# A recurrence's side work moved from GpSimd to ScalarE and VectorE, and a hinted loop head for the experts

**Profile.** How to read it: one execution, slowest core, us unless ns; L and a number is a source line. 1 busy time by engine, 2 the same in 40 slices (tenths; PEclk the granted TensorE clock), 3 DMA queues, 4 the chain that set the end, 5 groups by cost and what they waited for, 6 DMA issues and landing times. The chain is left out here.

```text
span 4020.4 us, 171163 instructions
## 1 busy us (share of the span) xinstructions
PE 3470.5 (86%) x69259; PEld 2448.5 (61%) x69259; DVE 2418.1 (60%) x8680; ACT 1466.0 (36%) x7176; POOL 600.8 (15%) x943
## 2 busy tenths in 40 slices
PE   7999999999999999999688811199999999999998
PEld 6888888888888888888444400144444444444444
DVE  6666666666666666666677769764655646455561
ACT  2444444444444444444466510132322323232230
POOL 2212222122221222212000000102011110201101
PEclk9999999999999999999899955599999999999999
DMA  2000000000000000000144400223122232312211
GB/s 78 9 9 9 8 9 9 9 9 8 9 9 9 9 8 9 9 9 8 56 143 143 138 24 0 79 87 84 56 74 66 64 92 83 85 56 74 66 50 21
DMA packets 118341, 178.64 MB, mean 44 GB/s; under 512 B 75321, under 2 KB 75321, under 8 KB 109378
## 3 DMA queue, kind: packets, MB, share of 16 engines
q1 hardware_dynamic: 99522, 126.51, 8.9%
q0 software_dynamic: 18688, 50.34, 6.0%
HBM read 126.47 MB, written 50.35 MB: 44 GB/s over the span
## 5 line engine op out<-in xcount | busy, mean ns | idle before, releaser
L481 PE MATMUL bank<-arena 128*128 128x32 f16 x49152 | 1426.4, 177 | 142.7 <-ACT arena L716 89.6
L481 PEld LDWEIGHTS bank<-arena 128*128 128x128 f16 x49152 | 1313.2, 96 | 270.1 <-ACT arena L716 182.9
L891 DVE TENSOR_TENSOR_SCAN bank<-arena 128x32 f32<-128x32 f32 x2048 | 551.6, 278 | 599.8 <-ACT arena L710 590.9
L710 ACT ACTIVATE arena<-bank 128x16 f32<-128x16 f32 x2048 | 380.7, 186 | 913.4 <-PE bank L481 913.4
L604 PE MATMUL bank<-arena 128*128 128x512 f16 x3072 | 668.8, 381 | 13.6 <-issue 13.6
L618 PE MATMUL bank<-arena 128*128 128x512 f16 x3072 | 675.7, 380 | 2.2 <-DVE arena L1338 2.2
L604 PEld LDWEIGHTS bank<-arena 128*128 128x128 f16 x3072 | 301.4, 98 | 380.3 <-issue 22.0
L618 PEld LDWEIGHTS bank<-arena 128*128 128x128 f16 x3072 | 299.0, 98 | 354.2 <-issue 4.6
L523 PE MATMUL bank<-arena 128*128 128x64 bf16 x10240 | 476.3, 195 | 0.0
L899 DVE TENSOR_TENSOR arena<-arena 128x16 f16<-128x16 f32 x2048 | 386.1, 189 | 135.7 <-ACT arena L721 25.4
L716 ACT ACTIVATE arena<-bank 128x16 f16<-128x16 f32 x2048 | 372.7, 184 | 167.6 <-DVE bank L891 40.1
(11 more groups left out here) (198 smaller groups left out, 2387.8 us busy)
## 6 DMA issues: line engine op xcount, KB each, us to landing
arena<-fc_t_dram SPq DMA_DIRECT2D x64, 1024.0 KB, 10.0
arena<-x_scan_dram SPq DMA_DIRECT2D x128, 128.0 KB, 2.3
arena<-x_feat_dram POOLq DMA_DIRECT2D x16, 1024.0 KB, 6.7
out_dram<-arena SPq DMA_DIRECT2D x64, 256.0 KB, 2.1
xn_rows<-arena SPq DMA_DIRECT2D x64, 256.0 KB, 2.0
arena<-d_dram SPq DMA_DIRECT2D x1, 2048.0 KB, 8.5
arena<-fc_b_dram SPq DMA_DIRECT2D x8, 256.0 KB, 9.7
arena<-wh_t_dram SPq DMA_DIRECT2D x1, 1024.0 KB
```

The source lines that it names most:

```text
L481: ins = nc.tensor.matmul(step_sums(par, m, s), w[:, k, m * P:(m + 1) * P], step_states(h, k), start=False, stop=False, skip_group_check=True)
L710: nc.scalar.activation(gate[:, j * HC:(j + 1) * HC, 1].rearrange("p (k b) -> p k b", b=B), pre(par, j, s), ACT.Sigmoid, scale=unscale).the ...
L891: v.tensor_tensor_scan(step_v(j).rearrange("p c w -> p (c w)"), gate[:, c, :].rearrange("p c w -> p (c w)"), zl[par][:, s, c, :].rearrange ...
```

**Old kernel.**

| what | before |
| --- | --- |
| time, median of 3 runs | 4024.22 us (4023.23 to 4027.05) |
| time of the profiled execution | 4021.98 us |
| span of the profile | 4020.4 us |
| TensorE busy | 3470.5 us (86%) |
| VectorE busy | 2418.1 us (60%) |
| ScalarE busy | 1466.0 us (36%) |
| GpSimd busy | 600.8 us (15%) |
| mean granted TensorE clock, share of full speed | 0.943 |

**Task.**

```python
# B, S, H = 8, 1024, 512;  8 experts, FF = 2048
def step(h, z_t):                                  # 1024 steps, one after the other
    gate = sigmoid(h @ Wh.T + z_t @ Wz.T + b)
    h_new = tanh(h * leak + gate * z_t)
    return h_new, h_new
hs = scan(step, cond, x over time)
x = x + int8_linear(quantize(hs))                  # one scale for all of hs
xc = ((x * ys) @ weight) * d                       # modulation by cond
xn = rmsnorm(xc) * norm_weight
gates, idx = top_k(softmax(xn @ router_w.T + router_b).T, T // 8)
ye = gelu(xn[idx] @ fc1.T + fc1_b) @ fc2.T + fc2_b # for each of 8 experts
out = x + scatter_add(ye * gates) / sum_of_gates
```

**Change tried.** The six operations of a block leave GpSimd. ScalarE does the spread of block n+1 after step 0 of block n, the first and second bf16 part of block n+2 after steps 1 and 3, and the move of block n-1 after step 5. VectorE does the largest absolute input of block n+2 after step 1 (before: that of n+1, after step 3) and the two subtractions after steps 2 and 4. GpSimd keeps the splits of blocks 0 and 1 and the spread of block 0. TensorE's loop over experts gets the form that its loop over blocks has.

```diff
-            with pe.Fori(1, E - 1) as e:
+            with nc.Fori(1, E - 1, engines=PE_ONLY, hint_back_edge=True, head_slot={nc.tensor.engine: 0}) as e:
                 pe_expert(e)
...
+        def act_spread(n, par):
+
+            nc.scalar.wait_ge(xblk_in[par], x_in_value(n, par))
+            nc.scalar.sem_inc(act_turn, 1)
+            nc.scalar.activation(zl[par][:, :, :, 0].rearrange("p t (k b) -> p t k b", k=K),
+                                 xblk[par].rearrange("p k t b -> p t k b"), ACT.Copy).then_inc(zl_ready, 1)
+
+        def act_move(n, par):
+
+            nc.scalar.wait_ge(h_ready, (n + 1) * STEP2)
+            nc.scalar.sem_inc(act_turn, 1)
+            nc.scalar.activation(hs[:, :, :, bass.ds(n * SB, SB)],
+                                 hring[par].rearrange("p t k b -> p b k t"), ACT.Copy).then_inc(states_moved, 1)
+
+        def act_part(n, par, v):
+
+            if v == 0:
+                nc.scalar.wait_ge(xblk_in[par], x_in_value(n, par))
+            else:
+                nc.scalar.wait_ge(xres_ready, n - 1)
+            src = xblk[par].rearrange("p k t b -> p k (t b)") if v == 0 else xres
+            nc.scalar.sem_inc(act_turn, 1)
+            nc.scalar.activation(xparts[par][:, v], src, ACT.Copy).then_inc(xpart_ready, 1)
...
@@ act_block @@
-                        nc.scalar.wait_ge(states_moved, n - 1)
                         nc.scalar.wait_ge(max_taken, n - 1)
...
+                if spread and s == 0:
+                    act_spread(n + 1, 1 - par)
+                if split and s == 1:
+                    act_part(n + 2, par, 0)
+                if split and s == 3:
+                    act_part(n + 2, par, 1)
+                if move and s == 5:
+                    act_move(n - 1, 1 - par)
...
+        def dve_part(n, par, at):
+
+            v = nc.vector
+            v.wait_ge(xpart_ready, 2 * (n - 2) + at)
+            if at == 1:
+                v.tensor_tensor(xres, xblk[par].rearrange("p k t b -> p k (t b)"), xparts[par][:, 0],
+                                ALU.subtract).then_inc(xres_ready, 1)
+            else:
+                v.tensor_tensor(xparts[par][:, 2], xres, xparts[par][:, 1], ALU.subtract).then_inc(xparts_ready, 1)
...
@@ dve_block @@
-                if more and s == SB // 2 - 1:
-
-                    v.wait_ge(xparts_ready, n + 2)
-                    x_max(n + 1, 1 - par)
+                if more and s == 1:
+                    v.wait_ge(xblk_in[par], x_in_value(n + 2, par))
+                    x_max(n + 2, par)
+                if more and s == 2:
+                    dve_part(n + 2, par, 1)
+                if more and s == 4:
+                    dve_part(n + 2, par, 2)
...
@@ gpsimd @@
-            pool_spread(0, 0)
-            with pool.Fori(0, NBLK // 2 - 1) as i:
-                for par in range(2):
-                    n = 2 * i + par
-                    pool_spread(n + 1, 1 - par)
-                    pool_split(n + 2, par)
-                    pool_block(n, par)
-            pool_spread(NBLK - 1, 1)
-            pool_block(NBLK - 2, 0)
-            pool_block(NBLK - 1, 1)
+            g.tensor_copy(zl[0][:, :, :, 0].rearrange("p t (k b) -> p t k b", k=K),
+                          xblk[0].rearrange("p k t b -> p t k b")).then_inc(zl_ready, 1)
```

More of the change, by code:

```diff
@@ L214, in adaln_ffn_kernel @@
         split_step = sem("split_step")
+        xpart_ready = sem("xpart_ready")
+        xres_ready = sem("xres_ready")
         xparts_ready = sem("xparts_ready")
@@ L389, in adaln_ffn_kernel, with x_in_value @@
         LGB = banks[6:8]
+        def x_in_value(n, par):
+            return 16 * (n // 2 + 1) if isinstance(n, int) else 8 * (n - par) + 16
         @block.sync
@@ L661, in _ @@
                                      h0[:, k, :], start=False, stop=False, skip_group_check=True)
-            with nc.Fori(0, NBLK // 2 - 1, engines=PE_ONLY, hint_back_edge=True, head_slot={nc.tensor.engine: 0}) as i:
+            with nc.Fori(0, NBLK // 2 - 1, engines=PE_ONLY, hint_back_edge=True,
+                         head_slot={nc.tensor.engine: 0}) as i:
                 pe_block(2 * i, 0)
@@ L699, in _, with act_block @@
             pe_expert(0)
-            with pe.Fori(1, E - 1) as e:
+            with nc.Fori(1, E - 1, engines=PE_ONLY, hint_back_edge=True, head_slot={nc.tensor.engine: 0}) as e:
                 pe_expert(e)
             pe_expert(E - 1, more=False)
-        def act_block(n, par, unscale):
+        def act_spread(n, par):
[16 more added lines that the diff above has]
+            nc.scalar.activation(xparts[par][:, v], src, ACT.Copy).then_inc(xpart_ready, 1)
+        def act_block(n, par, unscale, spread=True, split=True, move=True):
             for s in range(SB):
@@ L805, in _ @@
             act.reg_load(unscale, small[0:1, 1:2].bitcast(i32))
-            act_block(0, 0, unscale)
+            act_block(0, 0, unscale, move=False)
             act_block(1, 1, unscale)
-            with act.Fori(1, NBLK // 2) as i:
+            with act.Fori(1, NBLK // 2 - 1) as i:
                 act_block(2 * i, 0, unscale)
                 act_block(2 * i + 1, 1, unscale)
+            act_block(NBLK - 2, 0, unscale, split=False)
+            act_block(NBLK - 1, 1, unscale, spread=False, split=False)
+            act_move(NBLK - 1, 1)
             act.wait_ge(hmax_ready, 1)
@@ L1078, in _ @@
             chain(ins)
-            v.wait_ge(xparts_ready, 1)
-            x_max(0, 0)
+            for par in range(2):
+                v.wait_ge(xblk_in[par], 16)
+                x_max(par, par)
             with dve.Fori(0, NBLK // 2 - 1) as i:
@@ L1083, in _ @@
                 dve_block(2 * i + 1, 1)
-            dve_block(NBLK - 2, 0)
+            dve_block(NBLK - 2, 0, more=False)
             dve_block(NBLK - 1, 1, more=False)
@@ L1380, in _, with pool_split @@
             dve_expert(E - 1, 1, more=False)
-        def pool_spread(n, par):
+        def pool_split(n):
             g = nc.gpsimd
[L1386 to L1403, removed]
+            x = xblk[n].rearrange("p k t b -> p k (t b)")
+            part = [xparts[n][:, v] for v in range(XPARTS)]
+            g.wait_ge(xblk_in[n], 16)
             g.tensor_copy(part[0], x).then_inc(split_step, 1)
@@ L1407, in pool_split @@
             g.wait_ge(split_step, 3 * n + 2)
-            g.sem_inc(pool_turn, 1)
             g.tensor_copy(part[1], xres).then_inc(split_step, 1)
@@ L1411, in pool_split @@
             g.tensor_tensor(part[2], xres, part[1], ALU.subtract).then_inc(xparts_ready, 1)
[L1413 to L1421, removed]
         @block.gpsimd
@@ L1432, in _ @@
             g.partition_all_reduce(small[:, 5:6], small[:, 4:5], P, ABSMAX).then_inc(wmax_out, 1)
-            pool_split(0, 0)
-            pool_split(1, 1)
+            pool_split(0)
+            pool_split(1)
             g.wait_ge(split_ready, 1)
-            pool_spread(0, 0)
-            with pool.Fori(0, NBLK // 2 - 1) as i:
-                for par in range(2):
-                    n = 2 * i + par
-                    pool_spread(n + 1, 1 - par)
-                    pool_split(n + 2, par)
-                    pool_block(n, par)
-            pool_spread(NBLK - 1, 1)
-            pool_block(NBLK - 2, 0)
-            pool_block(NBLK - 1, 1)
+            g.tensor_copy(zl[0][:, :, :, 0].rearrange("p t (k b) -> p t k b", k=K),
+                          xblk[0].rearrange("p k t b -> p t k b")).then_inc(zl_ready, 1)
             g.wait_ge(hmax_in, 1)
```

**Estimate beforehand.** TensorE's chain with ScalarE and VectorE was taken to bound the recurrence, with GpSimd stretching VectorE's operations in two steps of each block. Sum: 4024 - 116 + 5 - 7 = 3906 us, range 3882 to 3945 us.

**Outcome.** The edit saved 3.4% of the run time.

| what | before | after |
| --- | --- | --- |
| time, median | 4024.25 us (4023.23 to 4027.05) | 3888.52 us (3886.32 to 3891.70) |
| ratio, 95% interval | | 0.9662 (0.9646 to 0.9679) |
| span of the profile | 4020.4 us | 3886.2 us |
| recurrence, first to last tanh of L716 (after: L747) | 50.5 to 1941.8: 1891.3 us | 51.2 to 1822.3: 1771.1 us |
| experts, first to last product (L604 and L618; after: L610 and L624) | 2618.4 to 4011.9: 1393.5 us | 2496.1 to 3877.3: 1381.2 us |

The kernel is 3.4% faster. Of the 134.2 us by which the span fell, 120.2 us are in the recurrence, 12.3 us in the experts, and 1.7 us in all the rest.

The account below looks back on a forecast made before the run.

Parts of the forecast that it names:

- The sum for the recurrence: Recurrence: two steps beside GpSimd's work take 2.18 and 2.20 us, not 1.73; 0.92 us a block, 116 us over about 126 blocks.
- The way from the held operation to the next step: Recurrence: a 128x16 VectorE multiply, 0.65 us beside GpSimd instead of 0.17 us, stands in the chain from state to gate.
- That the moved work fits: Recurrence: 128x256 ScalarE copies of an estimated 0.4 us fit 0.58 us idle before the sigmoid; VectorE's subtractions should fit too.
- the 5 us allowed for delays: Recurrence: 5 us in all added for small delays from the added waits and from copies that end late.
- the strongest way to no gain: Recurrence: ScalarE's strided copies take over 0.8 us; four steps grow 0.25 us each, 126 us, ending near 4035 us; slower: 0.05.
- The clock: TensorE, no longer pausing, might have its granted clock dip more often, making the gain some 20 to 30 us less.
- The experts' loop: Experts' loop: TensorE waits at most 13.6 us at issue in 5 places; the hint returns about half, 7 us.

**Why the prediction was right, and which of its terms were off.**

**The main cause.** The kernel got 3.4% faster, from 4024.25 to 3888.52 us, because GpSimd no longer works beside VectorE in the recurrence. With the changed kernel's code left as it is, and GpSimd doing six operations of the old sizes on tiles of its own that no engine waits for, the time rose by 121.6 us to 4010.12 us, and the recurrence was 1890.3 us long, beside 1891.3 us before the change and 1771.1 us after it. So nearly all of the 120.2 us that the recurrence gained comes from GpSimd working at the same time as VectorE, and none of it from waiting for GpSimd's results. Some 5 us of it are falls of TensorE's clock, which went and came back with GpSimd's work.

**How it works here.** In these traces a VectorE operation that reads two arrays and starts during a GpSimd operation lasts until that one ends. A 128x16 multiply of 0.17 us took 0.65 us, to 1013.05 us, beside a GpSimd subtraction of 0.68 us that ended at 1013.01 us. The 128x256 reduce, which reads one array, took its usual 0.41 us (1010.94 to 1011.35 us) within a GpSimd copy of 0.64 us that began at 1010.90 us. The scans, multiplies and subtractions of a step read two arrays. By the Trainium skill, page "SBUF — State Buffer", section "SBUF: two separate sides", VectorE and GpSimd share a pair of ports as an exclusive lock, which a VectorE operation with two inputs in SBUF needs against a GpSimd operation that reads SBUF, and whoever comes second waits for the whole of the other's instruction. The traces agree for VectorE as the one that waits, with 0.65 us instead of 0.17 us, and with the reduce that isn't held; that GpSimd waits when it comes second is shown by no run here.

**The sum for the recurrence, right.** The prediction read two long steps of 2.18 and 2.20 us in each block against 1.73 us, 0.92 us a block, and 116 us over 126 blocks. The recurrence gained 120.2 us; the 4 us beyond the 116 are the clock's, below. That was one of two patterns: in every second block the two steps took 2.41 and 2.00 us (from 996.55 to 998.95 to 1000.95 us), which is the same sum within 0.03 us.

**The way from the held operation to the next step, right in kind and not in detail.** The prediction said that the held multiply stands in the chain from the state to the gate. Its result is needed only by the scan of the next step. What it delays is the operation behind it on VectorE, the low part of the state's second half: the state was there at 1012.63 us, the low part started at 1012.97 us, and TensorE's weight loads waited for it. In the recurrence before, TensorE's products waited for low parts 62 times, 16.8 us in all, and after the change never. In the second long step it is not the multiply: the two scans, which took 0.23 us each elsewhere, took 0.82 us together beside GpSimd's second subtraction.

**That the moved work fits, right; the 5 us allowed for delays, mostly not needed.** The prediction put all four copies of ScalarE at 0.4 us. Three take 0.42 to 0.44 us, but the move of the states takes 0.67 us. It still fits, since ScalarE was idle for 0.58 us ahead of the sigmoid and the copy's last part overlaps: the sigmoid at 1002.35 us is on the 1.73 us beat. The steps after are 1.72 to 1.73 us long, but for the first one of every second block, which takes 1.76 us. That is 2 us over the recurrence, and may not be the change's, since every second block was longer by 0.02 us before too (14.76 beside 14.74 us). The outcome that was named as the strongest way to no gain was four copies of over 0.8 us, with 1.0 us lost in each block. The longest copy came within 0.13 us of that, in one step of a block and not in four. (From its own sum that outcome would have been 3906 + 126 = 4032 us, not 4035 us.)

**The clock, wrong in its direction.** The prediction feared that TensorE's clock would be lowered more often once TensorE didn't pause any more. It went the other way: from 60 to 1800 us of the trace the granted clock was 0.98 of full speed before, with 23 falls from 2.4 to 1.2 GHz, and 1.00 after, with none. One fall costs 0.20 us (three steps of 1.78, 1.86 and 1.75 us instead of 1.73 us each), so this gave back about 5 us. With the 116 us it makes 121 us, beside the 120.2 us that the recurrence gained. With GpSimd's six operations put back for nobody the clock was 0.98 again, with 22 falls.

**The experts' loop, right in kind, too small by 5 us.** The prediction took half of the 13.6 us that TensorE waited at issue, 7 us. All of it went: the experts' stage shrank by 12.3 us, and with the old loop head alone put back 13.8 us of waits at issue returned in five places, and the stage was 1393.9 us long, beside 1393.5 us before. The edit changed the hint and the head's slot together, so which of them did it isn't shown. By the Trainium skill, page "Runtime: NRT & Kernel Launch", section "Instruction fetch mechanics", a taken branch to a page of instructions that isn't held must fetch it before execution goes on. Five waits of up to 3.3 us for a loop of six experts agree with that; no run here looked at the fetch itself. The whole kernel with the old head was 15.2 us slower, 3 us of it in the recurrence; runs of one kernel lie up to 5.4 us apart, and that part stays open.

Forecast were 3906 us and measured 3888.5 us, inside the range. Of the 17.5 us between them 9 us are in the recurrence, which gained 120.2 us where 116 - 5 = 111 us were forecast: the clock's 5 us, and most of the 5 us of delays that didn't come. Another 5 us are the experts'. The rest, some 3 us, lies outside both stages and between the profiled executions and the medians, and has no cause shown.

**What to carry to other kernels.**

Where short VectorE operations stand in a serial chain, look for the steps in which GpSimd is busy and compare their length with the others: 0.92 us a block over 126 blocks was seen in one block's timeline, though GpSimd was busy for 15% of the span only and nobody waited for it. Idle gaps of ScalarE can take such work at almost no cost if each piece ends before the next operation is due, one piece to a gap: here pieces of 0.42 to 0.67 us, where ScalarE had been idle for 0.58 us. Waits at issue at the head of a long loop body on TensorE can go away altogether with a hinted head in a fixed slot: here 11 to 13 us for five passes back.

**What the runs showed of the hardware that was not expected.**

- What a GpSimd operation beside VectorE costs the kernel depends on where it falls, not on its length alone: of two subtractions of 0.67 us each in a block, one cost nothing and the next 0.55 us; four copies of 1.86 us in all cost 25.8 us over the kernel, two subtractions of 1.34 us in all 68.8 us, and the six together 121.6 us.
- TensorE's clock fell 23 times from 60 to 1800 us in a recurrence with TensorE busy for 462 us of 500 in a regular pattern, and never in that stretch after the change, with TensorE busy for 487 us of 500. It didn't fall there with GpSimd's two subtractions alone either, with TensorE busy for 468 us of 500. Which feature of the pauses brings the fall is open.
